# Even product load, counts twenty groups ahead and a reordered tail in a two-layer graph network kernel

## What was changed

Five things. `plan()` gives each slot a room of its own (18 matmuls up to slot 49, then 24, then 42 where no counts are left) in place of 36, takes sums from 8 pairs up, and holds the pairs of chunks 5 and 6 in their final banks once the counts are done. From slot 8 every fourth slot, 20 times, works out the counts of a second group, so that the counts end about twenty groups ahead of the edges. Slots with few products work out their edge features up to four times more (`AGAIN`, writing the same values again), and slot 2 does so 12 times. The last group goes tile by tile, its last tile with 5 rows. The tail is written out by hand: the node steps of blocks 23 and 24 are interleaved, both begin with their bias row, and the chunks end in the order 5, 0, 1, 2, 3, 4, 6. The scratch for the DMAs' descriptors is halved to make room for a second buffer of one-hots.

```diff
@@ -77,28 +77,61 @@
     def end(self, pairs, slot):
         self.pairs, self.end_slot = pairs, slot
         self.d0, self.d1 = min(d for d, _ in pairs), max(d for d, _ in pairs) + 1
+        if slot is not None:
+            self.evict_slot = min(max(slot + 1, NODE_SLOT[self.d1 - 1] + READY), GROUPS)
         assert sorted({d for d, _ in pairs}) == list(range(self.d0, self.d1))
 
 
 FILL = 36
-LEAST = 12
+LEAST = 8
+LATER = 4
+
+
+def room_of(u):
+
+    return FILL // 2 if u < 50 else 2 * FILL // 3 if COUNTED[u] else FILL + 6
+
+
+
+EXTRA_FROM, EXTRA_EACH, EXTRAS = 8, 4, 20
+
+
+def counted_in():
+
+    found, at = [], 0
+    for u in range(GROUPS):
+        n = 2 if u >= EXTRA_FROM and (u - EXTRA_FROM) % EXTRA_EACH == 0 and u < EXTRA_FROM + EXTRAS * EXTRA_EACH else 1
+        found.append(list(range(at, min(at + n, GROUPS))))
+        at = min(at + n, GROUPS)
+    return found
+
+
+COUNTED = counted_in()
+COUNT_SLOT = {v: u for u, vs in enumerate(COUNTED) for v in vs}
+HOLD_FROM = COUNT_SLOT[GROUPS - 1] + 1
+HELD = (5, 6)
 
 
 def plan():
+
 
     left = {(d, b) for d in range(BLOCKS) for b in range(BLOCKS)}
     sums, fill = [], [[] for _ in range(GROUPS)]
     now, todo = None, []
     for u in range(GROUPS):
-        room = FILL
-        while room >= PARTS:
+        room = room_of(u)
+        held = sorted(((d, b) for d, b in left if d // ZONES in HELD and u >= HOLD_FROM
+                       and NODE_SLOT[b] + READY <= u), key=lambda p: p[::-1])[:room // PARTS]
+        fill[u] += [(None, pair) for pair in held]
+        left -= set(held)
+        room -= PARTS * len(held)
+        while room >= PARTS and u < GROUPS - 1:
             if not todo:
-                if len(sums) >= 2 and u < sums[-2].end_slot + 2:
-                    break
-                there = {c: sorted((d, b) for d, b in left if d in zones(c)
-                                   and max(NODE_SLOT[d], NODE_SLOT[b]) + READY <= u) for c in range(CHUNKS)}
+                there = {c: sorted((d, b) for d, b in left if d in zones(c) and c not in HELD
+                                   and NODE_SLOT[b] + READY <= u and NODE_SLOT[d] + READY <= u + 1 + LATER
+                                   and COUNT_SLOT[last_group(d)] < u) for c in range(CHUNKS)}
                 c = max(there, key=lambda c: len(there[c]))
-                if len(there[c]) < LEAST:
+                if len(there[c]) < LEAST or len(sums) >= 2 and u < sums[-2].evict_slot + 1:
                     break
                 now, todo = Sum(len(sums), c, there[c]), list(there[c])
                 sums.append(now)
@@ -109,14 +142,19 @@
             if not todo:
                 now.end(now.pairs, u)
     if todo:
-        now.end(now.pairs[:-len(todo)], GROUPS - 1)
+        now.end(now.pairs[:-len(todo)], GROUPS - 2)
     return sums, fill, left | set(todo)
 
 
 SUMS, FILLERS, LEFT = plan()
+
+
+FEWEST, WAKE = 16, 48
+AGAIN = [max(0, (WAKE if u == 2 else FEWEST) - PARTS * len(FILLERS[u]) + GROUP - 1) // GROUP if 2 <= u < GROUPS - 1 else 0
+         for u in range(GROUPS)]
 EVICT = {}
 for s in SUMS:
-    EVICT.setdefault(min(s.end_slot + 1, GROUPS), []).append(s)
+    EVICT.setdefault(s.evict_slot, []).append(s)
 
 
 OWN = 4
...
@@ -208,7 +246,7 @@
         ef = edge.take(PEDGES, BF16).rearrange("p (k e) -> p k e", k=2)
         ef_d = edge.take(2 * SEG).rearrange("p (k c) -> p k c", k=2)
         ef_p = edge.take(PARTS * SEG, BF16).rearrange("p (k q c) -> p k q c", k=2, q=PARTS)
-        mv = edge.take(GROUP * CCOLS // 2, F16).rearrange("p (j c) -> p j c", j=GROUP)
+        mv = edge.take(GROUP * CCOLS, F16).rearrange("p (g j c) -> p g j c", g=2, j=GROUP)
         ob = edge.take(2 * (GROUP - 1) * BLOCK // 2, F16).rearrange("p (g j b) -> p g j b", g=2, j=GROUP - 1)
         ob_last = edge.take(BUFS * BLOCK // 2, F16).rearrange("p (g b) -> p g b", g=BUFS)
         od = edge.take(2 * GROUP * WIN).rearrange("p (g j w) -> p g j w", g=2, j=GROUP)
...
@@ -405,13 +446,13 @@
 
         psE, psP, psA = bank(0), bank(1, WIN), [bank(2, CCOLS), bank(3, CCOLS)]
         psG = [bank(4), bank(5)]
-        ACC_BANK = [4, 5, 6, 7, 2, 0, 1]
+        ACC_BANK = [4, 5, 6, 7, 0, 2, 3]
         psV = bank(7)
         gE = bank(7)
         banks = [(n, min(n + BANK, NODES)) for n in range(0, NODES, BANK)]
 
         def node_banks(q):
-            return (bank(6), bank(7)) if q < BLOCKS - 1 else (bank(2), bank(3))
+            return (bank(6), bank(7)) if q < BLOCKS - 1 else (bank(0), bank(1))
 
         block = ctx.enter_context(nc.Block())
 
...
@@ -578,14 +619,17 @@
                                            bias=bias1[:, h:h + 1], scale=scale1[:, h:h + 1])
             ins.then_inc(r_done, 1)
 
-        def node_y(pe, q):
+        def node_y(pe, q, parts=True):
             _, psY = node_banks(q)
-            pe.wait_ge(r_done, q + 1)
             if 0 < q < BLOCKS - 1:
                 pe.wait_ge(res_done, q)
+                if parts:
+                    pe.wait_ge(rest_done, q)
+            nc.tensor.matmul(psY[:, 0:D], brow[:, 3, :], brow[:, 0, :], start=True, stop=False)
+            pe.wait_ge(r_done, q + 1)
             for h in range(HALVES):
-                nc.tensor.matmul(psY[:, 0:D], rT[:, h, :], wm2[:, h, :], start=(h == 0), stop=False)
-            nc.tensor.matmul(psY[:, 0:D], brow[:, 2, :], brow[:, 0, :], start=False, stop=True).then_inc(y_done, 1)
+                mm = nc.tensor.matmul(psY[:, 0:D], rT[:, h, :], wm2[:, h, :], start=False, stop=(h == HALVES - 1))
+            mm.then_inc(y_done, 1)
 
         def node_moments(dve, q):
             _, psY = node_banks(q)
@@ -628,13 +672,14 @@
 
         def node_out1(pe, q, parts=True):
             _, psY = node_banks(q)
-            pe.wait_ge(x1T_done, q + 1)
             if q:
                 pe.wait_ge(res_done, q)
                 if parts:
                     pe.wait_ge(rest_done, q)
-            nc.tensor.matmul(psY[:, D:3 * D], x1T[:, :], w12T, start=True, stop=False)
-            nc.tensor.matmul(psY[:, D:2 * D], brow[:, 2, :], brow[:, 1, :], start=False, stop=True).then_inc(o1_done, 1)
+            pe.wait_ge(y_sb, q + 1)
+            nc.tensor.matmul(psY[:, D:3 * D], brow[:, 3, :], brow[:, 1:3, :].rearrange("p k d -> p (k d)"), start=True, stop=False)
+            pe.wait_ge(x1T_done, q + 1)
+            nc.tensor.matmul(psY[:, D:3 * D], x1T[:, :], w12T, start=False, stop=True).then_inc(o1_done, 1)
 
         def node_res(dve, q):
             _, psY = node_banks(q)
...
@@ -773,8 +818,10 @@
         def gather(pool, u):
             for j in range(GROUP):
                 t = u * GROUP + j
-                pool.indirect_dma_start(gathered_tile(u, j), None, x, bass.IndirectOffsetOnAxis(idx[:, t:t + 1], 0))\
-                    .then_inc(gathered[u % RING], 16)
+                n = min(P, EDGES - t * P)
+                pool.indirect_dma_start(gathered_tile(u, j)[0:n, :], None, x,
+                                        bass.IndirectOffsetOnAxis(idx[0:n, t:t + 1], 0))\
+                    .then_inc(gathered[u % RING] if u < GROUPS - 1 else end_rows[j], 16)
 
         def edges_sp(sp):
             loads_at = {max(s - AHEAD, 0): q for q, s in enumerate(NODE_SLOT)}
...
@@ -811,14 +858,44 @@
                                       start=first and k == 0, stop=last and k == PARTS - 1)
             return mm
 
+        def acc(c):
+            return bank(ACC_BANK[c])
+
+        LAST = BLOCKS - 1
+        opened = set()
+
+        def free(pe, c):
+
+            if c < 2:
+                pe.wait_ge(evicted[c], sum(s.bank == c for s in SUMS))
+            elif c == 2:
+                pe.wait_ge(x1T_done, BLOCKS - 1)
+            elif c == 3:
+                pe.wait_ge(res_done, BLOCKS - 1)
+                pe.wait_ge(rest_done, BLOCKS - 1)
+            elif c == 4:
+                pe.wait_ge(x1T_done, BLOCKS)
+            else:
+                pe.wait_ge(copied, TILES)
+
+        def add_pairs(pe, pairs):
+
+            for d, b in pairs:
+                c = d // ZONES
+                if c not in opened:
+                    free(pe, c)
+                mm = products(acc(c), d, b, c not in opened, (d, b) == (zones(c)[-1], LAST))
+                opened.add(c)
+            return mm
+
         def edges_pe(pe):
-            def features(u):
+            def features(u, times=1):
                 k, e0 = u // 2 % 2, u % 2 * GEDGES
                 if u % 2 == 0:
                     pe.wait_ge(ef_in[k], 16 * len(FEATURE_PARTS) * (u // 4 + 1))
                 if u:
                     pe.wait_ge(sum_done, u)
-                for j in range(GROUP):
+                for j in list(range(GROUP)) * times:
                     mm = nc.tensor.matmul(psE[:, j * D:(j + 1) * D], ef[0:STACK, k, e0 + j * P:e0 + (j + 1) * P],
                                           wc[:, :], start=True, stop=True)
                 mm.then_inc(e_done, 1)
...
@@ -827,8 +904,11 @@
                 pe.wait_ge(od_done, v + 1)
                 if v:
```

(278 more changed lines are left out.)

36 lines of the change are left out of this document (22 added, 14 removed).

## The program it belongs to

```python
e = (edge_feat @ We1 + be1) @ We2 + be2
msg = relu(e + x[src])
pooled = segment_sum(msg, dst, num_segments=3125)
h = (1.0 + eps) * x + pooled
h = relu(bn(h @ Wm1 + bm1)) @ Wm2 + bm2
x = layernorm(x + bn(h))
out1 = x @ W1.T + b1
aggr = segment_sum(x[src], dst, num_segments=3125)
return layernorm(x + out1 + aggr @ W2.T + b2)
```

## Baseline

| what | before |
|---|---|
| time, median of 3 (range) | 589.87 us (586.03 to 590.04) |
| the profiled execution's own time | 586.26 us |
| its span | 584.5 us |
| granted TensorE clock, mean | 0.869 |
| PE busy | 492.3 us (84%) |
| DVE busy | 407.1 us (70%) |
| ACT busy | 327.8 us (56%) |
| POOL busy | 409.6 us (70%) |

### One profiled run, no edit

How to read it: one execution, slowest core, us unless ns; L and a number is a source line. 1 busy time by engine, 2 the same in 40 slices (tenths; PEclk the granted TensorE clock), 3 DMA queues, 4 the chain that set the end, 5 groups by cost and what they waited for, 6 DMA issues and landing times.

```text
span 584.5 us, 14427 instructions
## 1 busy us (share of the span) xinstructions
PE 492.3 (84%) x4288; PEld 395.4 (68%) x4288; DVE 407.1 (70%) x1712; ACT 327.8 (56%) x814; POOL 409.6 (70%) x423
## 2 busy tenths in 40 slices
PE   1299999998998888787877998898998988988991
PEld 0167677776776676566755876685777876867891
DVE  4697767768778867577776677767667777676353
ACT  1276666647656656455655565555555656564325
POOL 6777777777777777777777777777777777776000
PEclk9999999999567885598987888986987997899996
DMA  7623332333323332232333333232332333332003
GB/s 240 160 76 93 77 87 77 87 79 87 93 75 84 82 87 70 78 92 70 88 82 84 81 86 79 76 86 72 79 90 74 85 81 79 86 79 60 1 20 93
DMA packets 74337, 49.05 MB, mean 84 GB/s; under 512 B 53464, under 2 KB 67214, under 8 KB 74126
## 3 DMA queue, kind: packets, MB, share of 16 engines
q0 software_dynamic: 13312, 27.29, 16.6%
q1 hardware_dynamic: 60941, 20.77, 14.4%
HBM read 36.18 MB, written 1.60 MB: 65 GB/s over the span
## 4 chain that ended last, share of the span: by engine, by line
POOL 46%; PE 23%; issue 17%; DVE 8%; DMA 2%; ACT 1%; SPq 1%; DVEq 0%; ACTq 0%
POOL work L776 43%; PE ps L832 6%; PE ps L810 6%; PE ps L847 4%; POOL AT L776 3%; DVE work L909 2%; PE ps L567 1%; DMA work<-in_x,idx 1%; PE ps L822 1%; PE ps L636 1%; PE ps L587 1%; DMA bases<-in_first 1%; DVE work L941 1%; DVE work L899 1%; ACT work L1125 1%
## 5 line engine op out<-in xcount | busy, mean ns | idle before, releaser
L776 POOL DMA_INDIRECT work<-in_x,idx x336 | 329.7, 981 | 103.6 <-issue 101.5
L965 ACT CAST AT<-ps 128x350 f32 x416 | 197.0, 474 | 101.2 <-PE ps L850 63.6
L847 PE MATMUL ps<-work 128*128 128x350 f16 x416 | 141.2, 381 | 18.8 <-ACT AT L965 10.8
L909 DVE TENSOR_SCALAR work<-work 128x350 f16<-128x350 f16 x416 | 109.4, 319 | 22.4 <-PE ps L847 22.0
L832 PE MATMUL ps<-work 128*128 128x39 f32 x672 | 111.3, 323 | 7.2 <-issue 7.1
L832 PEld LDWEIGHTS ps<-work 128*128 128x128 f32 x672 | 104.0, 236 | 16.8 <-issue 11.2
L810 PE MATMUL ps<-AT 128*128 128x128 bf16 (+1 forms) x1575 | 111.5, 232 | 0.0
L941 DVE TENSOR_TENSOR work<-ps,work 128x512 f32<-128x512 f32 x84 | 57.9, 689 | 72.4 <-DMA work<-in_x,idx 72.1
L810 PEld LDWEIGHTS ps<-AT 128*128 128x128 f16 (+1 forms) x1575 | 103.2, 106 | 0.5
L847 PEld LDWEIGHTS ps<-work 128*128 128x128 f16 x416 | 55.9, 134 | 60.9 <-ACT AT L965 33.5
L776 POOL DMA_INDIRECT AT<-in_x,idx x80 | 78.9, 986 | 24.4 <-issue 23.8
(11 more groups left out here) (118 smaller groups left out, 463.8 us busy)
## 6 DMA issues: line engine op xcount, KB each, us to landing
work<-work SPq DMA_DIRECT2D x312, 32.0 KB
work<-in_x,idx POOLq DMA_INDIRECT x336
work<-in_efT SPq DMA_DIRECT2D x52, 64.0 KB
hT<-in_xT SPq DMA_DIRECT2D x1, 1600.0 KB, 11.3
xb<-in_x SPq DMA_DIRECT2D x25, 64.0 KB, 2.3
out<-work SPq DMA_DIRECT2D x6, 256.0 KB
AT<-in_x,idx POOLq DMA_INDIRECT x80
AT<-in_rows SPq DMA_DIRECT2D x1, 512.0 KB, 4.0
```

The lines of the kernel that those rows point to most:

```text
L776: pool.indirect_dma_start(gathered_tile(u, j), None, x, bass.IndirectOffsetOnAxis(idx[:, t:t + 1], 0))\
L847: nc.tensor.matmul(psA[j % 2], own[j], mv[:, j, :], start=True, stop=False, skip_group_check=True).then_inc(mv_used, 1)
L909: nc.vector.tensor_scalar(mv[:, j, :], iota[:, 0:CCOLS], m_key[:, t:t + 1], None, ALU.is_equal).then_inc(mv_done, 1)
L965: nc.scalar.copy(AT[:, :, bass.ds(base[j], CWIN)], psA[j % 2].rearrange("p (a w) -> p a w", w=CWIN)).then_inc(copied, 1)
```

## Expected

GpSimd's 416 row gathers at 1.28 us each, some 533 us, were taken to pace the kernel unchanged; a tail 10 to 11 us shorter would end the span near 574 us, about 579 us on the median, range 572 to 588.

## Timing with the edit

The edit cost 5.0% of the run time.

The changed kernel takes 617.17 us (median of four runs, 616.18 to 620.4), the kernel before 588.83 us beside it: a ratio of 1.0498, 95% interval 1.0441 to 1.0555. It is 5% slower. Its profiled execution has a span of 614.4 us against 584.5 us.

A forecast was written before the change was run, and what follows sets the result against it.

The forecast's parts named there:

- The tail: After the last rows are added at 541.1 us, 43.4 us remain; the span was to end 10 to 11 us earlier.
- some 57 product pairs fewer: Behind the loop: 50 pairs plus an estimated 30 stay where about 137 stood, saving 9.8 us of TensorE.
- a sooner start of the last block: Behind the last gather: counts no longer stand ahead and the final tile has 5 rows, 3 to 4 us sooner.
- VectorE's 2.1 us a chunk: At the end: VectorE's chain binds, seven chunks take 15 us from about 550 us, the rest some 8.
- the loop's term in the sum: Until the last gather: 416 gathers of 1.28 us, some 533 us, none removed; the other changes gain almost nothing there.
- The repeated features: In the loop's slots on TensorE: 16 more matmuls cost about 1 us in a slot of 5.1 us.
- a burst in group 2: Early in the loop: repeated features raise TensorE's clock before 133 us, which pays for the added matmuls.
- The other side: In the loop: clock drops, extra counts and repeats hold TensorE above 5.1 us a group, gathers stall: 598 us; slower 0.11.

## Looking back

### Why the prediction was wrong

The changed kernel took 617.17 us beside 588.83 us; 579 us with a range of 572 to 588 us had been forecast.

**The tail came out as forecast, somewhat better.** The forecast was 10 to 11 us off the part behind the last gather, by some 57 product pairs fewer (80 left of 137), a sooner start of the last block and VectorE's 2.1 us a chunk. 77 pairs were left, and from the end of the last gather to the end of the span the kernel took 33.6 us in place of 46.1 us: 12.5 us less. Had the gathers ended as before, at 538.4 us, the span would be 572.0 us, where 574 us had been forecast.

**The step that failed: the loop's term in the sum was nothing.** Counts worked out early, spread products and repeated features were to leave the end of the last gather where it was, since the gathers pace the loop; that they cost time when TensorE falls behind was said, but a slot was worked out for the repeats alone (1 us of 5.1), not for a second count. This was read from the gathers' own row (981 ns and 0.3 us behind it, 416 times), which is right for the kernel before. But a pace of 5.13 us a group (4 x 1.283 us) leaves only as much room as the other engines have below it, and this room went unmeasured. Over four slots the changed kernel took 22.6 us where the gathers need 20.5 us. 19 such fours make 2.1 x 19 = 40 us, close to the 42.4 us by which the last gather ended later (580.8 us against 538.4 us). The buffers ahead, eight groups and later four, put the payment off but don't pay: GpSimd waited for the first time in earnest at group 36, for 13.3 us, and 49.7 us in all, where before it had waited about 1 us.

**The main cause: the counts of a second group in 19 slots.** With each group's counts back in its own slot, and all else of the change left in but the hold of the last chunks, the smallest size of a sum and the earlier end of the eight buffers, the last gather ended at 541.1 us, 39.6 of the 42.4 us sooner, and four slots took 20.1 us. The counts' total is the same in both kernels. They were moved out of the last nineteen slots, which are bound by the gathers and gain nothing by it but room for products, into slots 8 to 83, 1.25 groups' counts a slot, where the pace then tipped over.

**A second count costs more than its matmuls, since it is a serial row through three engines.** VectorE writes its one-hots (1.85 us) ahead of the sum with the next gathered rows; ScalarE's relu waits for that sum; behind the relu stands the copy that frees one of the two PSUM banks for the second group's first tile; then copies free a bank each 0.6 us, and TensorE works out the next group's features only behind all four tiles. The slot with a second count took 7.7 us. The Trainium skill, TensorE: Matmul & The Clock Gate, section "Architectural detail: the array is 16× 32×32, not 1× 128×128", says that ScalarE and VectorE take their instructions strictly in order; the trace agrees: in slot 40 the counts of the first group's third tile were ready by 234.8 us, ScalarE copied them at 236.73 us behind the relu at 236.00 us, and TensorE stood idle for 2.33 us until 237.42 us.

With the next group's features put ahead of the second counts on TensorE, the last gather came 10.1 us sooner and the kernel took 604.33 us (ratio 1.0364 in place of 1.0498, a gain of 7.9 us, a fifth to a quarter of the 39.6 us). With the second one-hots cut from 1.85 to 1.23 us a slot, 11.8 us in 19 slots, it came 15.4 us sooner (10.7 us by the ratio of a single run), so VectorE's one-hots stand on this row with about their full length. The kernel before was itself 6.2 us quicker beside these two runs, which leaves both gains uncertain by some us, and they may overlap. How the rest of the 39.6 us divides between VectorE, ScalarE's copies and TensorE's own work was not measured; no run moved ScalarE's copy ahead of the relu.

**The repeated features were priced about right at the upper level, and their use was overrated.** "About 1 us" a slot for 16 more matmuls, and a burst in group 2 that raises the clock and pays for them, were the forecasts. 20 feature matmuls took 1.28 us in place of 0.38 us for four at the upper level (0.90 us more), but 2.31 in place of 0.60 us at the lower one (1.71 us more). The burst did raise the clock: a group's sum of eight matmuls took 1.06 us at 40 us where it had taken 1.91 us at 33 us, which agrees with the Trainium skill (same page, section "What's actually happening"), by which the slow clock is the default and activity releases it. The clock was then higher than before: of the sums from 62 us to slot 83, 64 of 76 took 1.06 us after (to 492 us) and 47 of 76 before (to 446 us). So a lower clock is not what cost the loop its time. Nor did the higher one pay. Without any repeats 12 of the 16 sums between 40 and 130 us took 1.91 us, in place of 4 of 16, and still the last gather ended 5.8 us sooner, at 575.0 us, the kernel taking 609.89 us (ratio 1.0403, interval 1.0331 to 1.0476, which overlaps with the change's 1.0441 to 1.0555). They were neither the cure nor the main cause.

**The other side was named, but priced too low and held unlikely.** TensorE above 5.1 us a group with stalling gathers was given 598 us and, with all that is slower, a chance of 0.11. The stalls came, and cost 42.4 us, not the some 20 between 579 and 598 us. The extra counts were named rightly as their source, a clock that falls back and a TensorE held up by its own work were not: the clock was higher than before, and TensorE, busy for 366.7 of the 430 us from 62 to 492 us, waited in the row with VectorE and ScalarE.

### What to carry to other kernels

An engine that paces a loop hides the others' work only up to its own pace: before work is moved into such a loop, measure how long a slot would take without the pacing engine, and compare this with the pace, slot by slot where the work is uneven. Buffers ahead delay a lag and show it late, here first at group 36. Work that is fetched forward belongs behind whatever the pacing engine's buffers wait for, in the order of every engine that takes part in it; here this was tried on TensorE alone, where it gave back a fifth to a quarter of the loss.

### What the runs showed of the hardware that was not expected

A single dense burst (52 feature matmuls, 4.70 us) raised TensorE from its lower level (1.2 GHz) to the upper one (2.4 GHz), but the level was held for no more than two groups in a loop whose TensorE was busy for 75.95 of 90 us: the sum at 43.2 us took 1.06 us, that at 46.8 us 1.91 us. Repeats in every slot lifted the mean granted clock from 0.61 to 0.79 in this stretch, and the loop was no faster for it. With the repeats and without the second counts, where TensorE's longest idle time in the stretch was 2.0 us, it was 0.95.

Four of VectorE's one-hot instructions in a row took 1.01 us at 350 columns and 0.56 us at a single one: with nearly all of the width gone, more than half of the time was left.

In the kernel before, the granted clock reads 1.00 from 14 to 131 us, where its first record stands, while a group's sum takes 1.91 us there until 125 us, and 1.06 us at 132 us: the durations, not that column, show the level in this stretch.
